# The first row of attention's values and tokens loaded during the projections, and the stores' source tile kept apart

### What does this kernel compute?

```python
def _L0_conv_ref(x, w_qkv, w_out):
    qkv = (x @ w_qkv).reshape(n, h, w, 3, N_HEADS, D_HEAD)
    q, k, v = ...
    q = q / D_HEAD ** 0.5
    k_nb = k[:, :, IH, IW, :]          # the 7x7 neighbourhood of each pixel
    logits = jnp.einsum('nghwe,nghwabe->nghwab', q, k_nb)
    attn = jax.nn.softmax(logits, axis=-1)
    o = jnp.einsum('nghwab,nghwabe->nghwe', attn, v_nb)
    return o @ w_out

x = x + _L0_conv_ref(_gn(x), L0_conv_w_qkv, L0_conv_w_out)
t = _to_tokens(x)
t = t + _L1_attn_ref(_ln_t(t), ...)
t = t + _L1_ffn_ref(_ln_t(t), ...)
```

### What does the change do?

- POOL loads values and tokens of all four tiles of attention's first row (eight transfers of 126 KB, four of 96 KB) in the projections, after the first row's window, once the values of the first two groups are stored. Their arrival has four semaphores of its own, `vx_first`, and PE waits on them for row 0 and on `vx_landed` from row 1 on.
- POOL loads its share of the second row's window (part 2 and the hot rows) before it leaves the projections, when the last low part is out. SP loads the other two parts of it at the head of attention, where the loads of row 0 stood.
- The tile `qk` of the projections becomes `k.qk_made`, which like `v_w` and `x_w` is allocated for the whole first layer. No tile of attention lies in its memory any more.
- DVE and ACT no longer wait for the stores at the head of attention. SP and POOL still do.

```diff
--- before.py
+++ after.py
@@ -317,6 +317,16 @@
                       of[parts[part], :, bass.ds(GRP * i, cols)].rearrange("(h d) n -> d h n", d=DH).bitcast(F32)).then_inc(landed, 16)
 
 
+def load_values_and_tokens(k, eng, i, c, landed):
+
+    v_img = k.v_pad.rearrange("(r c) d -> r c d", c=SIDE)
+    x_img = k.x.rearrange("(r c) d -> r c d", c=SIDE)
+    for ck in range(NCK):
+        eng.dma_start(k.v_w[:, c, ck, :],
+                     v_img[bass.ds(QR * i + KROWS * ck, KROWS), COL0[c]:COL0[c] + WC, :]).then_inc(landed, 16)
+    eng.dma_start(k.x_w[:, c, :], x_img[bass.ds(QR * i, QR), QC * c:QC * (c + 1), :]).then_inc(landed, 16)
+
+
 def load_hot_rows(k, pool, i, s):
 
     hot0 = PARTS * DH
@@ -334,7 +344,7 @@
         xn, v_sb, zeros = k.xn, k.v_sb, k.zeros
         xn_hi, xn_lo = sb("xn_hi", [P, 2, CH, GRP], F32R), sb("xn_lo", [P, 2, CH, GRP], F32R)
         w_hi, w_lo = sb("w_hi", [P, CH, 3 * D], F32R), sb("w_lo", [P, CH, 3 * D], F32R)
-        qk = sb("qk", [P, 2, 2 * CH, 2, GRP], F32R)
+        qk = k.qk_made
         w_hi_ready, w_ready = sem("w_hi_ready"), sem("w_ready")
         xn_made, xn_hi_ready, xn_ready = sem("xn_made"), sem("xn_hi_ready"), sem("xn_ready")
         qk_mm, hi_out, lo_out, v_mm, v_out = sem("qk_mm"), sem("hi_out"), sem("lo_out"), sem("v_mm"), sem("v_out")
@@ -367,6 +377,11 @@
             eng.wait_ge(qk_stored[0], 64)
             eng.wait_ge(qk_stored[1], 64)
 
+        def second_row_stored(eng):
+
+            eng.wait_ge(qk_stored[0], 128)
+            eng.wait_ge(qk_stored[1], 128)
+
         with stage_block(k, "qkv0") as block:
             @block.gpsimd
             def _(pool):
@@ -376,6 +391,14 @@
                 first_row_stored(pool)
                 load_window_part(k, pool, 0, 0, 2, k.high_landed[0])
                 load_hot_rows(k, pool, 0, 0)
+                for s in range(2):
+                    pool.wait_ge(v_stored[s], 16)
+                for c in range(TC):
+                    load_values_and_tokens(k, pool, 0, c, k.vx_first[c])
+                pool.wait_ge(lo_out, NM * NG)
+                second_row_stored(pool)
+                load_window_part(k, pool, 1, 1, 2, k.high_landed[1])
+                load_hot_rows(k, pool, 1, 1)
 
             @block.sync
             def _(sp):
@@ -513,8 +536,7 @@
 
 
         q_w, k_w = k.na_q, k.na_k
-        v_w = sb("v_w", [KC, TC, NCK, D])
-        x_w = sb("x_w", [QT, TC, D])
+        v_w, x_w = k.v_w, k.x_w
         x1_w = sb("x1_w", [QT, TC, D])
         neg_max = sb("neg_max", [QT, TC, HEADS])
         probs = sb("probs", [QT, 2, 2, KEYS])
@@ -531,9 +553,7 @@
         inv_done, widened, spread_done, half_normed, normed = sem("inv_done"), sem("widened"), sem("spread_done"), sem("half_normed"), sem("normed")
         proj_done, added = sem("proj_done"), sem("added")
         S_BANK, T_BANK, O_BANK, OB = 0, PAIRS, PAIRS + 2, 2
-        x_img = k.x.rearrange("(r c) d -> r c d", c=SIDE)
         x1_img = k.x1.rearrange("(r c) d -> r c d", c=SIDE)
-        v_img = k.v_pad.rearrange("(r c) d -> r c d", c=SIDE)
         k_img = k_w[:, :, :, :].rearrange("p s h (r c) -> p s h r c", c=SIDE)
 
         def before(i, c, p, n=1):
@@ -585,6 +605,9 @@
                         load_window_part(k, sp, i, s, part, qk_landed[s])
 
                 for i, s in rows(sp):
+                    if isinstance(i, int) and i == 0:
+                        load_qk(1, 1)
+                        continue
                     last = isinstance(i, int) and i == TR - 1
                     for c in range(TC):
                         if c == TC - 1 and not last:
@@ -592,10 +615,7 @@
                         t = TC * i + c
                         wait(sp, pv_done, HALVES * (t - TC + 1))
                         wait(sp, added, t - TC + 1)
-                        for ck in range(NCK):
-                            sp.dma_start(v_w[:, c, ck, :],
-                                         v_img[bass.ds(QR * i + KROWS * ck, KROWS), COL0[c]:COL0[c] + WC, :]).then_inc(vx_landed[c], 16)
-                        sp.dma_start(x_w[:, c, :], x_img[bass.ds(QR * i, QR), QC * c:QC * (c + 1), :]).then_inc(vx_landed[c], 16)
+                        load_values_and_tokens(k, sp, i, c, vx_landed[c])
 
             @block.gpsimd
             def _(pool):
@@ -621,7 +641,7 @@
                     load_hot_rows(k, pool, i, s)
 
                 for i, s in rows(pool):
-                    if not (isinstance(i, int) and i == TR - 1):
+                    if not (isinstance(i, int) and i in (0, TR - 1)):
                         load_high(i + 1, 1 - s)
                     for c in range(TC):
                         if (x := tile_before(i, c)):
@@ -661,7 +681,10 @@
                 def values(i, c, half):
                     t = TC * i + c
                     if half == 0:
-                        pe.wait_ge(vx_landed[c], 16 * NLOAD * (i + 1))
+                        if isinstance(i, int) and i == 0:
+                            pe.wait_ge(k.vx_first[c], 16 * NLOAD)
+                        else:
+                            pe.wait_ge(vx_landed[c], 16 * NLOAD * i)
                         wait(pe, added, t - OB + 1)
                     for p in (2 * half, 2 * half + 1):
                         wait_copied(pe, i, c, p)
@@ -713,10 +736,6 @@
 
             @block.vector
             def _(dve):
-                for s in range(2):
-                    dve.wait_ge(k.qk_stored[s], 64 * (NG // 2))
-                    dve.wait_ge(k.v_stored[s], 16 * (NG // 2))
-
                 def max_of(i, c, p):
                     n = SPT * i + PAIRS * c + p
                     dve.wait_ge(qk_done, n + 1)
@@ -775,10 +794,6 @@
 
             @block.scalar
             def _(act):
-                for s in range(2):
-                    act.wait_ge(k.qk_stored[s], 64 * (NG // 2))
-                    act.wait_ge(k.v_stored[s], 16 * (NG // 2))
-
                 def exp(i, c, p):
                     n = SPT * i + PAIRS * c + p
                     act.wait_ge(max_done, n + 1)
@@ -2509,6 +2524,10 @@
                 k.na_q = first_layer.enter_context(nc.sbuf_tensor("na_q", [P, 2, HEADS, GRP], F32R))
                 k.qk_landed = [first_layer.enter_context(nc.semaphore(f"qk_landed{s}")) for s in range(2)]
                 k.high_landed = [first_layer.enter_context(nc.semaphore(f"high_landed{s}")) for s in range(2)]
+                k.qk_made = first_layer.enter_context(nc.sbuf_tensor("qk_made", [P, 2, 2 * CH, 2, GRP], F32R))
+                k.v_w = first_layer.enter_context(nc.sbuf_tensor("v_w", [KC, TC, NCK, D], F32))
+                k.x_w = first_layer.enter_context(nc.sbuf_tensor("x_w", [QT, TC, D], F32))
+                k.vx_first = [first_layer.enter_context(nc.semaphore(f"vx_first{c}")) for c in range(TC)]
                 k.bad_set = first_layer.enter_context(nc.semaphore("bad_set"))
                 k.pad_stored = first_layer.enter_context(nc.semaphore("pad_stored"))
                 k.qk_stored = [first_layer.enter_context(nc.semaphore(f"qk_stored{s}")) for s in range(2)]
```

### What does the profiler show before the change?

One profiled execution on the slowest core, in us unless ns is written; L12 is line 12 of the kernel. 1 busy time (PEld: TensorE's weight loads), 2 busy tenths in 40 slices (PEclk: granted clock), 3 DMA queues, 4 the chain that ended last, 5 costly groups with the idle time before them and its releaser, 6 DMA issues. The chain is left out here.

```text
span 1456.2 us, 32417 instructions
## 1 busy us (share of the span) xinstructions
PE 1331.0 (91%) x10820; PEld 1203.3 (83%) x10820; DVE 996.8 (68%) x2275; ACT 725.4 (50%) x1932; POOL 381.6 (26%) x530
## 2 busy tenths in 40 slices
PE   3986999999789959989989899999799999999998
PEld 3986777777679859976668699988799999999998
DVE  5553898899789764447751488888467667666665
ACT  4454787788556424456641366655333333333332
POOL 2000222222221166002300255546313123123110
PEclk7997999999979969999999999999899999999999
DMA  7998777788221046124520000002200100200000
GB/s 225 283 351 270 238 248 239 254 265 279 86 59 55 12 158 182 37 70 104 133 50 0 5 1 1 1 1 63 62 1 0 59 26 22 84 1 0 12 23 32
DMA packets 100040, 145.45 MB, mean 100 GB/s; under 512 B 14170, under 2 KB 85658, under 8 KB 98402
## 3 DMA queue, kind: packets, MB, share of 16 engines
q1 hardware_dynamic: 88034, 106.16, 22.6%
q0 software_dynamic: 11904, 37.97, 9.4%
HBM read 98.23 MB, written 44.48 MB: 98 GB/s over the span
## 5 line engine op out<-in xcount | busy, mean ns | idle before, releaser
L2301 ACT ACTIVATE e_hid<-banks,g_small_rows 128x384 f32<-128x384 f32 x192 | 111.5, 581 | 247.8 <-PE banks L125 246.3
L790 ACT ACTIVATE na_probs<-banks,na_neg_max 96x252 f32<-96x252 f32 x384 | 174.4, 461 | 45.8 <-DVE na_neg_max L723 37.9
L2339 DVE CAST e_hid_hi<-e_hid 128x384 fp32r<-128x384 f32 x192 | 96.0, 500 | 144.2 <-ACT e_hid L2301 144.2
L125 PE MATMUL banks<-e_w_hi,e_hid_lo 128*128 128x256 f32 x576 | 162.7, 283 | 0.0
L124 PE MATMUL banks<-e_w_lo,e_hid_hi 128*128 128x256 f32 x576 | 162.5, 282 | 0.0
L123 PE MATMUL banks<-e_w_hi,e_hid_hi 128*128 128x256 f32 x576 | 162.1, 281 | 0.0
L723 DVE TENSOR_REDUCE na_neg_max<-banks 96x2 f32<-96x504 f32 x192 | 125.3, 668 | 26.1 <-PE banks L646 18.5
L123 PE MATMUL banks<-e_y_hi,e_w_hi 128*128 128x384 f32 x384 | 132.2, 344 | 2.9 <-PEq L1702 2.9
L2341 DVE TENSOR_TENSOR e_hid_lo<-e_hid,e_hid_hi 128x384 fp32r<-128x384 f32 x192 | 128.1, 667 | 6.7
L124 PE MATMUL banks<-e_y_lo,e_w_hi 128*128 128x384 f32 x384 | 130.4, 340 | 0.0
L125 PE MATMUL banks<-e_y_hi,e_w_lo 128*128 128x384 f32 x384 | 130.3, 339 | 0.0
(11 more groups left out here) (302 smaller groups left out, 3362.9 us busy)
## 6 DMA issues: line engine op xcount, KB each, us to landing
na_k<-k_parts SPq DMA_DIRECT2D x24, 672.0 KB, 7.6
k_w<-k_parts POOLq DMA_DIRECT2D x48, 288.0 KB, 6.8
na_v_w<-v_pad SPq DMA_DIRECT2D x96, 126.0 KB
q_parts<-qkv_qk SPq DMA_DIRECT2D x24, 384.0 KB, 3.6
k_parts<-qkv_qk SPq DMA_DIRECT2D x24, 384.0 KB, 4.1
na_q<-q_parts SPq DMA_DIRECT2D x24, 384.0 KB, 6.5
e_raw_w<-in_w SPq DMA_DIRECT2D x8, 1024.0 KB, 6.8
na_k<-k_parts POOLq DMA_DIRECT2D x12, 672.0 KB, 6.5
```

The costliest lines, as they stand in the source:

```text
L125: return nc.tensor.matmul(out, left[1], right[0], start=False, stop=last)
L790: nc.scalar.activation(probs[:, p % 2, e, :], banks[0:QT, S_BANK + p, e * KEYS:(e + 1) * KEYS], ACT.Exp, bias=neg_max[:, c, h:h + 1], accu ...
L2301: nc.scalar.activation(hid[m % RAW][:, :], banks[:, H_BANK + m % 2, 0:GRP], ACT.Gelu, bias=b1[:, n, m:m + 1]).then_inc(h_act, 1)
L2339: nc.vector.tensor_copy(hid_hi[:, m % RING, :], hid[m % RAW][:, :]).then_inc(hid_hi_ready, 1)
```

### How long did it take before?

| | |
|---|---|
| median of 3 runs | 1458.19 us (1454.14 to 1460.57) |
| the profiled execution: its time, its span | 1457.78 us, 1456.2 us |
| PE, PEld busy over the span | 91%, 83% |
| DVE, ACT, POOL busy over the span | 68%, 50%, 26% |
| HBM read, written | 98.23 MB, 44.48 MB |

### What happened to the run time?

Change in run time: +0.36%.

| | before | after |
|---|---|---|
| median of 20 runs | 1458.49 us (1450.06 to 1465.87) | 1463.76 us (1456.25 to 1470.84) |
| ratio after to before | | 1.0036, 95% interval 1.0022 to 1.0050 |
| the profiled execution: span | 1456.2 us | 1464.7 us |

The kernel became 5.3 us slower (3 to 7 us by the interval). The profiled execution lies 8.5 us above the one of before, more than the medians do, so it is read for where time moved and not for the total.

A forecast was written before the change was run, and what follows sets the result against it. Two things bound the kernel: waits and half clock at attention's start, and full DMA engines in the projections. Gains of 7.9 + 1.5 = 9.4 us less 3 give 6.4, so 1452 us from 1458.2, 8 times in 10 between 1446 and 1458.

The forecast's parts named there:

- The gain at attention's start: Head of attention, first row of tiles: two waits gone, 7.9 us, plus 1.5 us of clock, 9.4 us gained.
- DVE's wait for the last store: Attention's start: DVE's first reduction, released at 129.03 us by the last store of values, starts earlier; 2.1 us gained.
- PE's wait for the first values: Attention's start: PE stands 5.77 us before its first value product until values and tokens land; 5.8 us gained.
- 1.5 us of clock: Attention's start, at half clock from 130 to 140 us: with PE busy without a gap the clock rises sooner; an estimate.
- the two waits: Attention's start: DVE's for the last store and PE's for values and tokens, counted as 2.1 + 5.8 = 7.9 us.
- The load at the end of the stage: POOL's load of row 1 before the projections end: delays the last stores, nobody on the path waits; no cost counted.
- The 1.39 MB in full queues: Projections, about 62 to 70 us: moved loads cost up to 3.6 us more stall at 390 GB/s; 3 us taken.
- The way to the other side: Projections: stores of two or three groups held back, clock drops, 12 us lost against 9 gained, 1461 us; no separate chance.

### Why was the prediction wrong?

The prediction said 1452 us (between 1446 and 1458), 6.4 below the kernel before; the kernel took 1463.8 us, 5.3 above. **The cause is two costs of the new loads, one not seen and one undersized, which together outweigh a gain that came a little larger than forecast.** With both put right (the twelve loads of values and tokens issued after eight groups instead of two, and POOL's share of the second row at the head of attention) the kernel took 1452.9 us, 0.9949 of before (0.9927 to 0.9971).

**The gain at attention's start: right.** Forecast was 2.1 us for DVE's wait for the last store, 5.8 us for PE's wait for the first values, and 1.5 us of clock, 9.4 us in all. From PE's first score product to the end of DVE's work on the fourth tile the traces show it:

```profile
161.08 0.36 DVE L748 TENSOR_TENSOR na_o_t<-banks,na_o_t 128x192 f32<-128x192 f32 x1
```

is the fourth tile before, 34.9 us after the first product at 126.21, and

```profile
163.04 0.36 DVE L767 TENSOR_TENSOR na_o_t<-banks,na_o_t 128x192 f32<-128x192 f32 x1
```

after, 24.5 us after the first product at 138.55. That is 10.4 us gained. PE's idle time in this stretch went from 8.4 to 0.5 us, which is the 7.9 us of the two waits, and the same 290 product records took 24.5 us instead of 27.0, which is 2.5 us where 1.5 was put on the clock. The stretch took 24.5 to 25.6 us in all six kernels that load the values in the projections, and 34.9 and 35.2 in the two that do not. The two waits are not two separate gains: with the tile alone kept apart, PE's wait for the values grew from 5.8 to 8.1 us and the time did not move (0.9998 of before, 0.9976 to 1.0021). The 2.1 us count only where the values are there earlier too.

**The load at the end of the stage: the step that was missed.** The prediction let it delay only the last stores, for which nobody on the path waits. But POOL issued it 1 us before it left the stage, and POOL's drain there lasts until its transfers have landed: 9.1 us, from 129.0 to 138.1. All engines enter attention together, and all the others were done by 131.1, so PE stood 9.7 us instead of 3.4, a loss of 6.3 us. With that load put back at the head of attention the wait was 3.4 us again and the kernel took 1458.3 us (1.0006 of before, 0.9984 to 1.0027). With the same bytes issued by SP at the stage's end, SP's drain took 0.4 us, 4.7 us before its last transfer landed, and PE waited 6.5; the kernel took 1461.0 us. The trace of before had the warning: POOL's drain of 9.0 us after its window loads at 60 us, against 7 ns for SP's.

**The 1.39 MB in full queues: seen, but undersized.** The prediction took 3 us for it, from 1.39 MB at 390 GB/s and a part drained later. PE's stall grew from 4.1 to 9.2 us, by 5.1, and the clock was at 0.50 (1.2 GHz) when PE came back. With the loads issued after eight groups the stall was 5.0 us, and the kernel took 1458.4 us (0.9997 of before, 0.9977 to 1.0017), though PE's wait at the stage's end grew from 9.7 to 11.8 us there. The assumption behind the 3 us, that part of the bytes drains while PE works again, fails because PE waits for stores that move beside the loads: ACT could not write its slot until the store of keys had landed, a wait of 13.2 us instead of 8.1. These are the first two stores of keys behind the first row's window, from issue to landing, before (issued at 62.42 and 64.08 us) and after (63.49 and 65.28):

```profile
DMA to landing us min/median/max: 11.1/11.3/11.5
DMA to landing us min/median/max: 15.8/16.1/16.5
```

ACT waited for the second of each pair, which took 5.0 us longer. All of the 1.39 MB at 390 GB/s are 3.6 us, so the bytes alone do not make up 5.1. The DMA engines also moved less while both queues were at work, 287 GB/s from 70 to 76 us at a share of 1.05, against 390 at 1.06 before. That is 0.62 MB less in 6 us, or 1.6 us at 390 GB/s, an estimate that would close the sum; the two stretches also differ in what is loaded and stored, and no run separates this. The way to the other side that the prediction named, stores of two or three groups held back and 12 us lost in the projections, was half of it: one stall grew, by 5.1 us, and the rest of the loss lay at the stage's end.

The Trainium skill, page "DMA: Bandwidth & Descriptors", section "SWDGE vs HWDGE vs iDMA", says that a DMA engine takes turns between the queues that GpSimd's and SP's transfers come from. By that, POOL's loads do not queue behind SP's stores but hold them back from the moment they are issued; the trace agrees, as the store issued at 63.49 us, when at most three of the twelve loads (0.35 MB, 0.9 us at 390 GB/s by estimate) had been issued, already took 4.7 us longer than its like before. What the sharing costs beyond the bytes was not isolated: issued by SP instead, the loads held its stores from being issued at all, and the stall was 12.8 us.

**The sum.** By the traces: 10.4 us gained, 5.1 and 6.3 us lost, so 1.0 lost net by the fourth tile; this execution also stood about 1 us behind before any new load was issued (POOL's first window load at 60.31 us, against 59.33), and the fourth tile stands 2.0 us later. By the times of whole kernels the two losses are nearer to 11 us: 1463.8 with both, 1458.3 and 1458.4 with one each, 1452.9 with neither. The 4 us or so between the net loss at the fourth tile and the 5.3 of the medians are located in part only. They lie in the rows behind: the second row's values were wanted sooner and PE stood 2.59 us for them at 169.71, and from 164 to 400 us its waits for keys, values and tokens came to 16.8 us, against 13.3 before. But each execution has its own such waits and drops of the clock (the difference of the two profiled ones went from 2.0 us at the fourth tile to 0.3 at the sixteenth and 9.3 at the last).

The split between the two losses is less sure than their sum. Taken from PE's first product of the projections to the fourth tile, putting the second row's share back saved 6.2 us with the early loads of values and 6.3 with the late ones; the medians say 5.5 in both cases. Loading the values later saved 2.2 us in both cases by that stretch, since the stage's end took part of it again, but 5.4 and 5.5 by the medians. So the traces account for the whole cost of POOL's share of the second row, and leave some 3 us of the cost of the early loads unlocated; as each of these differences of medians is uncertain by 4 us or more, the 3 us may also be scatter.

### What carries over to other kernels?

Before a load is moved ahead into a slack engine, ask two things of the trace: what the DMA share is there, and what stands behind the load in the queues; the same twelve loads cost PE 5 us in a stall where the share was 1.03 to 1.06, and about 2 us, by a later end of the stage (5.25 us of waiting instead of 3.4), where it was 0.88. If it is POOL that issues near the end of a stage that all engines leave together, look up its drain, and let its last transfer land well before the end or issue it after. Of two waits in a row, price the first only together with the second: with the first alone taken away, the second grew from 5.8 to 8.1 us.

### What did the runs show of the hardware?

- POOL's drain at the end of a stage lasts until the transfers that it issued have landed: 9.1 us here, 9.0 in the kernel before, 8.4 to 13.4 in the six others, and in all eight it ended 0.2 to 0.8 us after the last landing. SP's lasted 7 to 13 ns with stores on their way, and 0.4 us right after three large loads.
- PE's clock fell from 2.4 to 1.2 GHz in its gap of 9.2 us and was at 0.65 on average over the 6 us in which it started again; from its first product of attention at 138.55 us PE was nearly always busy, and the clock was at 0.98 from 144 to 150 us. In the kernel before PE started again at 139.77 us after a gap of 5.8, and the same six microseconds show 0.85.
